# Third run step, read-backs in the loop and gate transposes in one batch of a graph and mixture-of-experts kernel

### What does this kernel compute?

```python
x = x + gnn(layernorm(x), gW1, gb1, gW2, gb2, prelu_a, edges)     # two hypergraph_conv layers
xf = layernorm(x)                                                # (3125, 256)
probs = softmax(xf @ gate_w + gate_b)                            # (3125, 8)
top2_vals, top2_idx = top_k(probs, 2)                            # cw: the two values, zero elsewhere
for k in range(8):                                               # H = 512
    acc += cw[:, k, None] * (gelu(xf @ W1[k] + b1[k]) @ W2[k] + b2[k])
x = x + acc
```

### What was edited?

There are three steps of expert tiles instead of two, with limits at 16, 21 and 25 node tiles, so `LIMITS` times eight experts make 24 runs. The results of node tiles 16 to 20 are added to the list that is read back and added in pairs ahead of the last scatter; four node tiles are left for the end. All four node tiles of a gate group are transposed in one batch into banks 6 and 7, the products follow two at a time after later strips, and the DVE reads the logits from PSUM, without the copies. The gate's ranks in the last block are formed after its last strip. The lower halves of the rows of the last five node tiles are made by GpSimd, after expert tiles 1 and 12, and no longer by DVE. The diff is cut; the rest are sizes of views, the rest of the arithmetic over three steps in place of two, and removed names.

```diff
--- before.py
+++ after.py
@@ -72,8 +72,11 @@
     CAP = NPAD
     ETILES = (TOP * N + NE * (P - 1)) // P
     A_TILES = (TOP * FIRST * P + NE * (P - 1)) // P - FTILES
-    AHEAD_OUTS = [(a, a + 2) for a in range(0, FIRST, 2)]
-    OUTS = [(FIRST, FIRST + 2), (NT - 1, NT), (FIRST + 2, FIRST + 6), (FIRST + 6, NT - 1)]
+    LIMITS = [FIRST, FIRST + 5, NT]
+    RUNS = len(LIMITS) * NE
+    B_DONE = (TOP * LIMITS[1] * P + NE * (P - 1)) // P
+    AHEAD_OUTS = [(a, a + 2) for a in range(0, FIRST, 2)] + [(FIRST, FIRST + 2), (FIRST + 2, FIRST + 4), (FIRST + 4, FIRST + 5)]
+    OUTS = [(LIMITS[1], LIMITS[1] + 1), (NT - 1, NT), (LIMITS[1] + 1, NT - 1)]
     EVEN = TAIL // 16 * 16
 
     with ExitStack() as ctx:
...
@@ -359,6 +363,7 @@
         FIRST_HALF_AT = 16
         SENDS_AT = {6: (16, 17), 7: (17, 18), 8: (18, 19), 9: (19, 20), 15: (20, 22), 16: (22, 24), 17: (24, 25)}
         TWICE = 2
+        LOGITS_AT = [(5, 8) if bi < NB - 2 else (3, 4) for bi in range(NB)]
         BACK_FROM = FTILES + A_TILES + 5
         IN_LOOP = (ETILES + 2 - BACK_FROM) // 2
 
@@ -591,8 +596,10 @@
                 sync_gather(e, t)
             for k in range(IN_LOOP):
                 first_nodes_out(e, k)
-                if k + 4 < len(AHEAD_OUTS):
-                    first_nodes_back(e, k + 4)
+                if AHEAD_OUTS[k + 4][0] == FIRST:
+                    for b in range(4):
+                        e.wait_ge(s_scattered[b], 16 * len(range(b, B_DONE, 4)))
+                first_nodes_back(e, k + 4)
             for b in range(4):
                 e.wait_ge(s_scattered[b], 16 * len(range(b, ETILES, 4)))
             for k, (a0, a1) in enumerate(OUTS):
@@ -605,6 +612,8 @@
                             e.dma_start(back[r0:r1, c, a0, :], picked_dram[c * NPAD + a0 * P + r0:c * NPAD + a0 * P + r1, :]).then_inc(loaded, 16)
             for k in range(IN_LOOP, len(AHEAD_OUTS)):
                 first_nodes_out(e, k)
+                if k + 4 < len(AHEAD_OUTS):
+                    first_nodes_back(e, k + 4)
             for k, (a0, a1) in enumerate(OUTS):
                 e.wait_ge(s_done, len(AHEAD_OUTS) + k + 1)
                 if a1 < NT:
...
@@ -713,6 +722,10 @@
                 e.wait_ge(s_result_out, t + 1)
                 e.indirect_dma_start(out=picked_dram, out_offset=bass.IndirectOffsetOnAxis(ap=to_row[:, t % 8:t % 8 + 1], axis=0),
                                      in_=yo[:, t % 4, :], in_offset=None).then_inc(s_scattered[t % 4], 16)
+                if t == 1:
+                    pool_y_rest(e, *TILES[NB - 2])
+                if t == 12:
+                    pool_y_rest(e, *TILES[NB - 1])
                 if t in SENDS_AT:
                     pool_send(e, *SENDS_AT[t])
 
@@ -727,6 +740,11 @@
             for a in range(*TILES[bi]):
                 e.wait_ge(s_y_high, a + 1)
                 e.tensor_tensor(yrow[:, a % 8, D:2 * D], ybuf[:, a % 4, :], yrow[:, a % 8, 0:D], ALU.subtract).then_inc(s_y_rest, 1)
+
+        def pool_y_rest(e, a0, a1):
+            for a in range(a0, a1):
+                e.wait_ge(s_y_high, a + 1)
+                e.tensor_tensor(yrow[:, a % 8, D:2 * D], y_tile(a), yrow[:, a % 8, 0:D], ALU.subtract).then_inc(s_y_rest, 1)
 
         def pool_parts(e, bi):
             for i in range(4 * bi, min(4 * bi + 4, 2 * NE)):
@@ -966,11 +984,13 @@
                 e.activation(ycol[:, a % 2, :], ps[:, 7, a % 2 * D:(a % 2 + 1) * D], ACT.Copy).then_inc(s_ycol, 1)
 
         def scalar_columns(e, bi):
-            for a in range(*TILES[bi]):
-                e.wait_ge(s_y_turned, a + 1)
+            b0, bn = GATES[bi]
+            for k in range(bn):
+                a = b0 + k
+                e.wait_ge(s_y_turned, a + 1 if k % 2 else a + 2)
                 if a >= 2:
                     e.wait_ge(s_logits, a - 1)
-                e.activation(ycol[:, a % 2, :], ps[:, 6 + a % 2, 0:D], ACT.Copy).then_inc(s_ycol, 1)
+                e.activation(ycol[:, a % 2, :], turned_tile(k), ACT.Copy).then_inc(s_ycol, 1)
 
         def scalar_gate(e, bi):
             bn = GATES[bi][1]
@@ -1172,10 +1192,12 @@
                                 if fb == FB - 1 and part == 1 and s == s1 - 1:
                                     ins.then_inc(s_p2, 1)
                         if s == 2 and bi >= 2:
-                            tensor_logits(e, bi - 2)
+                            tensor_turns(e, bi - 2)
+                        if bi >= 2 and s in LOGITS_AT[bi]:
+                            tensor_logits(e, bi - 2, LOGITS_AT[bi].index(s))
                         if s == 4 and bi >= 1:
                             tensor_weights(e, bi - 1)
-                        if s == 17 and bi >= 2:
+                        if s == (17 if bi < NB - 1 else NS - 1) and bi >= 2:
                             tensor_ranks(e, bi - 2)
 
         def y_tile(a):
@@ -1210,43 +1232,42 @@
                     ins = e.matmul(weight_slot(a), stT[:, (NB + bi) % 2, fb, k * P:(k + 1) * P], gw2T[:, fb, :], start=fb == 0, stop=fb == FB - 1)
                 ins.then_inc(s_wprod, 1)
 
-        def tensor_logits(e, bi):
-            b0, b1_ = TILES[bi]
-
-            def product(a):
-                e.wait_ge(s_ycol, a + 1)
-                if a == 0:
-                    e.wait_ge(s_gate_scaled, 1)
+        def tensor_turns(e, g):
+
+            b0, bn = GATES[g]
+            e.wait_ge(s_y, b0 + bn)
+            if g >= 1:
+                e.wait_ge(s_ranks_out, g)
+            else:
+                e.wait_ge(s_rest, 2 * NS)
+            for k in range(bn):
                 for fb in range(FB):
-                    ins = e.matmul(ps[:, 6 + a % 2, D:D + NE], ycol[:, a % 2, fb * P:(fb + 1) * P], gatew[:, fb, :], start=fb == 0, stop=fb == FB - 1)
+                    ins = e.transpose(turned_tile(k)[:, fb * P:(fb + 1) * P], ybuf[:, (b0 + k) % 4, fb * P:(fb + 1) * P], ident_f[:, :])
+                ins.then_inc(s_y_turned, 1)
+
+        def turned_tile(k):
+            return ps[:, 6 + k // 2, k % 2 * D:(k % 2 + 1) * D]
+
+        def tensor_logits(e, g, half):
+
+            b0 = GATES[g][0]
+            if g == 0 and half == 0:
+                e.wait_ge(s_gate_scaled, 1)
+            e.wait_ge(s_ycol, b0 + 2 * half + 2)
+            for k in (2 * half, 2 * half + 1):
+                a = b0 + k
+                for fb in range(FB):
+                    ins = e.matmul(ps[:, 6, k * NE:(k + 1) * NE], ycol[:, a % 2, fb * P:(fb + 1) * P], gatew[:, fb, :], start=fb == 0, stop=fb == FB - 1)
                 ins.then_inc(s_logits, 1)
 
-            if bi >= 1:
-                e.wait_ge(s_ranks_out, bi)
-            for a in range(b0, b1_):
-                if a - 2 >= b0:
-                    product(a - 2)
-                e.wait_ge(s_y, a + 1)
-                if a >= 2:
-                    e.wait_ge(s_logits_out, a - 1)
-                else:
-                    e.wait_ge(s_rest, 2 * NS)
-                for fb in range(FB):
-                    ins = e.transpose(ps[:, 6 + a % 2, fb * P:(fb + 1) * P], ybuf[:, a % 4, fb * P:(fb + 1) * P], ident_f[:, :])
-                ins.then_inc(s_y_turned, 1)
-            for a in range(max(b0, b1_ - 2), b1_):
-                product(a)
-
         def rank_bank(g):
-            return 6 + g % 2 if g < NGATE - 2 else 7
+            return 7
 
         def tensor_ranks(e, g):
             b0, bn = GATES[g]
             bank, n = rank_bank(g), bn * NE
             ph = pick_h[:, 0:bn, :].rearrange("p a k -> p (a k)")
             e.wait_ge(s_picked, g + 1)
-            if g < NGATE - 1:
-                e.wait_ge(s_logits_out, b0 + bn)
             e.matmul(ps[:, bank, 256:256 + n], tri_h[:, :], ph, start=True, stop=True)
             e.matmul(ps[:, bank, 320:320 + n], ones_sq[:, :], ph, start=True, stop=True).then_inc(s_ranked, 1)
 
...
@@ -1718,13 +1738,6 @@
                 e.tensor_scalar(y_tile(a), xt[:, a, :], mv[:, a, 0:1], rstd[:, a:a + 1], ALU.subtract, ALU.mult).then_inc(s_y, 1)
             yield
 
-        def vector_y_rest(e, a0, a1):
-
-            e.wait_ge(s_y_rest, TILES[NB - 2][0])
-            for a in range(a0, a1):
-                e.wait_ge(s_y_high, a + 1)
-                e.tensor_tensor(yrow[:, a % 8, D:2 * D], y_tile(a), yrow[:, a % 8, 0:D], ALU.subtract).then_inc(s_y_rest, 1)
-
         def vector_tail(e, v, settle):
 
             a0, a1 = TILES[NB - 1]
...
@@ -1774,12 +1778,8 @@
             ca, cb = cmp_a[:, 0:bn], cmp_b[:, 0:bn]
             per_node = rd[:, 0:bn].rearrange("p (a o) -> p a o", o=1).broadcast_to(shp3)
             low = lower[:, :, :].rearrange("p (o k) n -> p o k n", o=1).broadcast_to(shp4)
-            if bi < NGATE - 1:
-                e.wait_ge(s_logits_out, b0 + bn)
-                logits = logit_acc[:, 0:bn, :]
-            else:
-                e.wait_ge(s_logits, NT)
-                logits = ps[:, 5, 0:bn * NE].rearrange("p (a k) -> p a k", k=NE)
+            e.wait_ge(s_logits, b0 + bn)
```

(56 more changed lines are left out.)

### What did one profiled run look like?

How to read it: one execution, slowest core, us unless ns; L and a number is a source line. 1 busy time by engine, 2 the same in 40 slices (tenths; PEclk the granted TensorE clock), 3 DMA queues, 4 the chain that set the end, 5 groups by cost and what they waited for, 6 DMA issues and landing times.

```text
span 1032.3 us, 21062 instructions
## 1 busy us (share of the span) xinstructions
PE 956.0 (93%) x7666; PEld 692.6 (67%) x7666; DVE 627.4 (61%) x1672; ACT 428.4 (41%) x774; POOL 187.6 (18%) x230
## 2 busy tenths in 40 slices
PE   4788999999998999999999999999998899899991
PEld 1567989898987888886444445455566676577771
DVE  8876878778784354465111110467667678866785
ACT  5575878878675011111000001213233474455552
POOL 2200000000000011111000000335554044633321
PEclk9899999999999999999999999999998999999996
DMA  8553565656634687776444473626552422242555
GB/s 278 193 214 133 189 232 207 224 211 214 243 153 165 209 277 274 268 243 236 154 159 157 140 256 128 209 82 231 189 188 73 155 91 90 84 116 79 176 164 180
DMA packets 101807, 187.40 MB, mean 182 GB/s; under 512 B 7358, under 2 KB 78526, under 8 KB 101446
## 3 DMA queue, kind: packets, MB, share of 16 engines
q1 hardware_dynamic: 82598, 134.00, 37.6%
q0 software_dynamic: 15584, 48.56, 13.6%
q10 hardware_dynamic: 3520, 3.42, 1.1%
HBM read 109.07 MB, written 76.88 MB: 180 GB/s over the span
## 4 chain that ended last, share of the span: by engine, by line
PE 81%; DVE 11%; DMA 3%; issue 2%; ACT 1%; SPq 0%; POOL 0%; DVEq 0%; ACTq 0%; POOLq 0%
PE ps L1151 14%; PE ps L1086 13%; PE ps L1123 12%; PE ps L1170 12%; PE ps L1318 7%; PE ps L1298 6%; PE ps L1053 6%; PE ps L1117 3%; PE ps L1210 2%; PE ps L1308 2%; PE ps L997 2%; DVE blocks L1442 2%; DVE blocks L1440 2%; PE ps L1287 1%; DMA xt<-x 1%
## 5 line engine op out<-in xcount | busy, mean ns | idle before, releaser
L1123 PE MATMUL ps<-region 128*128 128x257 f16 x1250 | 165.2, 273 | 0.0
L1151 PE MATMUL ps<-ef,blocks 125*128 125x257 f16 x1250 | 141.8, 276 | 3.8 <-issue 3.8
L1170 PE MATMUL ps<-blocks,ef 125*128 125x512 f16 (+2 forms) x700 | 142.9, 366 | 1.6 <-DVE ef L1625 1.6
L1151 PEld LDWEIGHTS ps<-ef,blocks 125*128 125x128 f16 x1250 | 123.1, 99 | 22.5 <-issue 4.1
L1086 PE MATMUL ps<-region 128*128 128x512 f16 x625 | 135.9, 379 | 1.1 <-DVE ef L1625 1.1
L1123 PEld LDWEIGHTS ps<-region 128*128 128x128 f16 x1250 | 115.1, 98 | 12.1
L779 ACT ACTIVATE region<-ps 128x500 f16<-128x500 f32 (+1 forms) x175 | 95.6, 546 | 63.0 <-PE ps L1053 59.3
L1170 PEld LDWEIGHTS ps<-blocks,ef 125*128 125x128 f16 x700 | 69.4, 100 | 69.5 <-issue 4.1
L1086 PEld LDWEIGHTS ps<-region 128*128 128x128 f16 x625 | 60.9, 98 | 75.7 <-issue 1.6
L1442 DVE TENSOR_TENSOR blocks<-edge_cols,iota_h 128x1024 f16<-128x1024 f16 (+1 forms) x175 | 109.6, 626 | 0.0
L1053 PE MATMUL ps<-blocks 128*128 128x125 f16 x1250 | 101.3, 220 | 8.5 <-DVE blocks L1442 6.2
(11 more groups left out here) (302 smaller groups left out, 1223.9 us busy)
## 6 DMA issues: line engine op xcount, KB each, us to landing
ounts_src_side_then_rows<-region SPq DMA_DIRECT2D x25, 800.0 KB, 4.6
counts_dst_side<-region SPq DMA_DIRECT2D x25, 800.0 KB, 3.4
region<-ounts_src_side_then_rows SPq DMA_DIRECT2D x25, 800.0 KB, 4.3
blocks<-counts_dst_side SPq DMA_DIRECT2D x10, 1664.0 KB, 10.3
stage<-L_ffn_W POOLq DMA_DIRECT2D x32, 512.0 KB, 5.4
blocks<-counts_dst_side SPq DMA_DIRECT2D x10, 1536.0 KB, 6.5
weights_split<-region POOLq DMA_DIRECT2D x16, 512.0 KB, 5.2
region<-weights_split POOLq DMA_DIRECT2D x16, 512.0 KB, 6.0
```

Of the source, the lines that this page charges most:

```text
L1123: ins = e.matmul(ps[:, 4 + s % 2, 0:n], counts[:, a, :], feat[:, a, at:at + n], start=a == 0 and at == 0, stop=a == NT - 1 and at == LOW, ...
L1151: ins = e.matmul(ps[:, node_bank(b0 + k), 0:n], block_slot(h)[0:SROWS, s - s0, k * P:(k + 1) * P], ef[0:SROWS, s, at:at + n], start=s == 0 ...
L1170: ins = e.matmul(ps[:, 2 * (n % 2) + fb, 0:w], ef[0:SROWS, s, part * LOW + fb * P:part * LOW + (fb + 1) * P], block_slot(h)[0:SROWS, s - s ...
```

### How long did it take before?

| what | value |
|---|---|
| median of 3 runs | 1033.16 us (1032.57 to 1036.2) |
| profiled execution, its own time | 1034.11 us |
| its span | 1032.3 us |
| granted TensorE clock, mean | 0.969 |
| PE busy | 956.0 us (93%) |
| DVE busy | 627.4 us (61%) |
| ACT busy | 428.4 us (41%) |
| POOL busy | 187.6 us (18%) |
| chain that ended last | PE 81%, DVE 11%, DMA 3%, issue 2%, ACT 1% |

### Did it help?

The kernel now needs 0.95% less time.

The changed kernel takes 1024.65 us, the median of four runs (1020.57 to 1026.11), against 1033.95 us (1032.57 to 1036.2) for the kernel before, also over four runs. The ratio is 0.9905, with a 95% interval of 0.9888 to 0.9922. The profiled execution took 1026.11 us by its own time, with a span of 1024.3 us.

A forecast was written before the change was run, and what follows sets the result against it. The prediction kept PE as the bound in the second layer, with something other than dense matrix work setting the end at gate pieces and tail; 9 - 1 + 6 = 14 us off gave 1019 us, range 1011 to 1027 us.

The forecast's parts named there:

- 9 us in the second layer: Second layer's gate pieces and last block: the start of the experts comes 9 us earlier, as not all savings come through.
- 6 us in the tail: Behind the last scatter: DVE adds seven leftover tiles meanwhile, four remain, and the end comes 6 us earlier.
- 1 us lost in the expert loop: Expert loop: wider DVE arithmetic for 24 runs, less five subtractions, costs PE 1 us.
- about 2 us from each of four gate pieces: Second layer, four blocks: the batch removes the ping-pong with ACT and DVE, about 2 us in each.
- a 3.4 us wait for a logit copy: Last block: PE's 3.4 us wait behind DVE's dispatch work, within 6.5 us in all, cannot occur any more.
- 2.3 us for 16 instructions: Gate piece of four tiles, 4.3 us before: its 16 small products and transposes need about 2.3 us.
- DVE's chain starts later: Second layer: logits come some strips later, so DVE starts later; a reason not all the gain comes through, no size given.
- PE's wait for the first expert rows: Start of the experts: already 1.87 us; the rows hang on GpSimd's sends, which shift less than PE does.
- the forecast's 1023.5 us: Tail: loads of the four remaining tiles land by about 1021.5 and the last addition ends near 1023.5.
- The prediction's rival: Before expert tile 25: late row numbers and scatters hold PE about 20 us, giving 1039 us; slower by over 0.5%: 0.03.

### Why was the prediction right, and which terms were off?

**The main cause.** The kernel is 9.3 us faster for two reasons. The tail behind the last matmul is 5.3 us shorter, from 20.58 to 15.27 us, since five more node tiles are read back and added before or beside the last scatter; the kernel with the run steps alone took 1029.93 us against 1032.45 us. And PE goes from the first gate transpose to the first expert rows in 135.13 us, not 144.43 us, since it transposes four tiles at once, no longer waits for logit copies, and does the work behind the transposes mostly at full clock; the kernel with the gate batch and the moved subtractions alone took 1027.94 us against 1032.45 us. The two halves add up to 7.0 us by these medians. Of the 14.6 us of the two stages, 5.4 us are lost again between the first expert rows and the last matmul.

**The forecast.** It was 1019 us, in a range of 1011 to 1027 us, from 9 us in the second layer, 6 us in the tail and 1 us lost in the expert loop. The measured 1024.65 us lies inside the range, faster as forecast, with two thirds of the 14 us. The second layer's term came out by luck as much as by sizing, and the expert loop's was too small.

**The second layer: 9 us forecast, 9.3 us measured, as the difference of two larger amounts that the forecast did not have.** The prediction took about 2 us from each of four gate pieces and something of a 3.4 us wait for a logit copy. The piece itself was sized well. In the second block its transposes and gate products took 4.27 us before (696.28 to 700.55). With the gate products moved up to the third and fourth strip, in this timeline,

```profile
691.23 1.04 PE L1245 MATMUL ps<-ident_f,ybuf 128*128 128x128 f32 x8
...
698.99 11.39 PE L1190 MATMUL ps<-blocks,ef 125*128 125x512 f16 x52
```

they take 2.50 us, 1.8 us less (the forecast had 2.3 us for 16 instructions; the rows have 24). What it left out is the work behind the piece, eight strip products and sixteen weight products: these took another 1.6 us less, since the ping-pong had kept the granted clock at 0.93 over these 50 us and the batch leaves it at 1.00. Together the same set of instructions took 7.76 us where it had taken 11.14 us. Against that stood a cost that the prediction only named, that DVE's chain starts later. Its price was four waits of PE for DVE's ranks, 7.3 us in all. With the products moved up, and nothing else changed, these fell to 0.4 us, the stage took 126.28 us, and the kernel 1014.72 us. So the batch was worth 18 us in this stage, net of a longer wait for the first rows, and the late place of its products took back 8.9 us. That the rest came to the forecast's 9 us is luck.

**The first experts: the limit was named, but it was a new one.** The prediction said that PE's wait for the first expert rows hangs on GpSimd's sends, which shift less than PE does. After the change that is so. Before it, the rows did not hang on the sends: the last was issued at 793.85 and none took more than 3.5 us to land, but the load of the rows stood in SyncE's queue behind a bias broadcast that waits for PE's last strips. The timeline of SyncE before:

```profile
801.18 0.34 SPq L571 DMA_DIRECT2D ef<-L_ffn_b  x1
802.63 3.65 SPq L653 DMA_DIRECT2D blocks<-ounts_src_side_then_rows  x4
```

and after:

```profile
797.94 3.65 SPq L662 DMA_DIRECT2D blocks<-ounts_src_side_then_rows  x4
```

After the change the last send, issued at 792.06, landed at 797.07, and the load followed it. Counted from the first gate transpose, PE is ready for the experts 13.4 us earlier than before, but the sends start only 3.1 us earlier, so the wait for the rows grew from 1.87 to 5.94 us; that growth is already inside the 9.3 us. What the prediction left out is that PE comes out of such a wait at half clock: the eight weight products behind it took 3.72 us and not 1.95 us, and the stretch from the first rows to the first hidden product 3.89 us and not 2.00 us. The granted clock of 800 to 805 us was 0.50. The Trainium skill, in "TensorE: Matmul & The Clock Gate", under "What's actually happening", says that the default state is throttled and activity releases the throttle; the trace agrees, with 0.50 behind the idle stretch and 1.00 from 810 us on.

**The expert loop: 1 us forecast, 3.5 us measured.** This is the mis-sized term. PE's longest wait for DVE went from 2.02 to 3.67 us, and DVE's timeline has two parts of that. About 0.9 us comes from operations over the 31 tiles, which grew from 496 to 744 elements per partition, from about 0.66 to 0.91 us each, and stand in DVE's order between two steps that PE needs. With the run steps alone the loop lost 2.4 us; with the gate batch and the moved subtractions alone it lost 1.5 us. Rows of each kernel show both parts, the timeline of DVE before:

```profile
887.31 0.67 DVE L1955 TENSOR_TENSOR blocks<-blocks 128x496 f32<-128x496 f32 x1
...
890.89 0.17 DVE L1967 CAST blocks<-blocks 128x31 int32<-128x31 f32 x1
890.98 0.17 DVE L1968 TENSOR_SCALAR blocks<-blocks 128x31 f32<-128x31 f32 x1
```

and after:

```profile
883.56 0.92 DVE L1958 TENSOR_TENSOR blocks<-blocks 128x744 f32<-128x744 f32 x1
...
887.98 0.76 DVE L1973 CAST blocks<-blocks 128x31 int32<-128x31 f32 x1
888.07 0.70 DVE L1974 TENSOR_SCALAR blocks<-blocks 128x31 f32<-128x31 f32 x1
```

The second part is about 0.75 us, in steps that did not get wider. Three of them, 0.17 to 0.20 us each before, took 0.70 to 0.83 us; they ended within 0.05 us of each other and of a send of GpSimd, which took 1.58 us (887.16 to 888.74) where most take 0.97 us. All five kernels with three run steps show this and the two with two steps do not. Why is not shown.

Of the 1.5 us that the batch side lost in the loop, 0.6 us or so may go with the subtractions on GpSimd: with those back on DVE in the changed kernel the loop was 0.6 us shorter, by one profile of each. Another 0.5 us lies in the first hidden product behind the wait, at the slow clock (1.97 us with the batch side alone and not 1.46 us); the last few tenths stay open.

**The tail: 6 us forecast, 5.3 us measured.** The steps came as they were put. DVE's leftover additions ran to 1016.48, beside the last loads, and the last addition ended at 1021.69, 2.6 us before the end, where it had ended at 1029.6. Counted from the last result product, which ended at 1009.03 and not at 1011.72, that is 12.7 us, where the forecast's 1023.5 us makes 11.8 us. The timeline after the change:

```profile
1013.20 0.80 SPq L609 DMA_DIRECT2D region<-rows_of_picks  x2
...
1015.48 1.00 DVE L2011 SCALAR_TENSOR_TENSOR xt<-work,wgt,xt 128x256 f32<-128x256 f32 x2
...
1019.21 0.48 DVE L1512 SCALAR_TENSOR_TENSOR xt<-region,wgt,xt 128x256 f32<-128x256 f32 x1 [0.89 <-DMA region<-rows_of_picks]
...
1021.00 0.69 DVE L1519 TENSOR_TENSOR xt<-xt,region 128x512 f32<-128x512 f32 x1
```

**The slower side did not come.** The prediction's rival was that late row numbers would hold PE for 20 us at expert tile 25. No wait for rows appears in the loop behind the first tile. Counted from the first hidden product, the changed kernel was 3.6 us behind the kernel before at expert tile 24 and at the last tile, so nothing more was lost from there on.

**What stays open.** How much an earlier start of the rows would give by itself was not settled. With the bias broadcast moved behind the first loads of rows, the last send landed in 2.44 us and not in 5.01 us, and the wait for rows fell to 3.28 us. But PE then waited 1.95 us for ACT, the moved broadcast landed so late that DVE's first step on hidden rows began 1.7 us after the hidden product had ended, and the kernel took 1025.54 us. A kernel that relieves all three was not tried.

### What carries over to other kernels?

When work is taken out of a loop of engines that hand to each other, look at when the next engine in the loop gets its input, not only at what the busy engine saves: products moved a few strips later were free for PE's own order and cost 8.9 us through DVE's chain, 6.9 us of it as waits in front of the next batch and most of the rest as slow work behind one of them. Read the idle time of the engine that is not the bottleneck (DVE stood 8.11 us before a gate group) to see that its chain starts late. Before a limit is named, look at what released the waiting transfer: the rows had hung on PE's own strips and not on GpSimd. And price a wait of the matmul engine with the slow work behind it, which here added 1.9 us to a wait that had grown by 4.1 us.

### What did the runs show of the hardware?

- A gate piece of small transposes and products with gaps of 0.25 to 0.35 us was followed by a lower granted clock: between 650 and 750 us the two kernels with the ping-pong showed 0.93 in both halves, a mean of the levels 1.2 and 2.4 GHz, and all five with the batch 1.00. The matmuls behind each piece were the ones that paid, eight of them with 2.94 us in place of 1.89 us. Whether the gaps or the small instructions close together do it was not taken apart.
- The landing of a GpSimd scatter depends on what else is in flight. With a bias broadcast issued beside them, eight sends landed in 2.5 to 7.0 us; with the broadcast issued later, in 2.4 to 2.7 us, and in the kernel before, where it was issued behind them too, in 2.4 to 3.5 us. The Trainium skill, in "DMA: Bandwidth & Descriptors", under "Anatomy of one DMA — SWDGE (gpsimd) path", gives a fixed cost of about 2.0 us for such a transfer; the undisturbed 2.4 us agrees with that and the 7.0 us is not explained by it.
- Two DVE instructions at the start of GpSimd's subtractions took 0.35 and 0.48 us; with the subtractions back on DVE the same two took 0.19 and 0.22 us. The Trainium skill, in "SBUF — State Buffer", under "SBUF: two separate sides", describes a port pair shared by the two engines that one holds for a whole instruction. That may be the reason, but the trace does not show it: the first of the two started 0.28 us ahead of the subtractions.
